# Moving the second layer norm's normalisation and transposes into the opening of the expert stage

**Profile.** How to read it: one execution, slowest core, us unless ns; L and a number is a source line. 1 busy time by engine, 2 the same in 40 slices (tenths; PEclk the granted TensorE clock), 3 DMA queues, 4 the chain that set the end, 5 groups by cost and what they waited for, 6 DMA issues and landing times.

```text
span 1624.1 us, 51948 instructions
## 1 busy us (share of the span) xinstructions
PE 1279.4 (79%) x19515; PEld 1046.8 (64%) x19515; DVE 1401.7 (86%) x5985; ACT 1064.7 (66%) x1634; POOL 575.1 (35%) x841
## 2 busy tenths in 40 slices
PE   3856799999999996116887987978888887988554
PEld 2534799999999996103444755755765765765543
DVE  5575699999999997885799989999999999999944
ACT  2765798898888983324346567577577577567634
POOL 0110000000000002601165766666666766666653
PEclk9965799999999998556665868786786788787767
DMA  7989221111212112211000000000000000000000
GB/s 185 164 206 261 89 89 47 64 72 46 89 46 89 46 46 75 78 56 35 1 1 1 15 15 2 16 15 2 16 15 2 16 15 2 16 13 3 15 14 8
DMA packets 36356, 80.61 MB, mean 50 GB/s; under 512 B 7515, under 2 KB 26510, under 8 KB 35981
## 3 DMA queue, kind: packets, MB, share of 16 engines
q1 hardware_dynamic: 27544, 53.27, 9.5%
q0 software_dynamic: 3744, 22.14, 7.1%
q10 hardware_dynamic: 4820, 1.85, 0.5%
HBM read 85.22 MB, written 13.95 MB: 61 GB/s over the span
## 4 chain that ended last, share of the span: by engine, by line
PE 18%; DVE 17%; issue 7%; ACT 7%; POOL 3%; POOLq 0%; DVEq 0%; ACTq 0%; DMA 0%
PE f_psz L72 4%; PE f_psb L1261 4%; PE f_psb L1251 3%; DVE f_idx L1485 3%; DVE f_zr L1474 2%; PE f_psq L72 2%; DVE f_idx L1480 2%; PE f_psz L1194 2%; PE f_pss L1168 2%; DVE f_top L1478 2%; DVE f_top L1470 2%; POOL f_ob L1663 2%; DVE f_oa L1536 1%; ACT f_near L1337 1%; ACT f_qT L1314 1%
## 5 line engine op out<-in xcount | busy, mean ns | idle before, releaser
L528 ACT ACTIVATE g_amask<-yT,g_nv 128x1664 fp8e4<-128x1664 f32 x256 | 407.4, 1670 | 49.5 <-PE g_acc L606 40.7
L606 PE MATMUL g_acc<-g_xo,g_amask 128*128 128x132 f16 (+1 forms) x3584 | 216.2, 216 | 3.0 <-DVE g_amask L577 2.8
L606 PEld LDWEIGHTS g_acc<-g_xo,g_amask 128*128 128x128 fp8e4 x3584 | 203.5, 96 | 3.4 <-DVE g_amask L577 3.0
L698 POOL TENSOR_SCALAR r_flag<-adjd 128x208 f32<-128x208 f32 x1 | 0.9, 933 | 494.1 <-POOLq L503 494.1
L606 PE MATMUL g_acc<-g_xo,adjT 128*128 128x66 f16 x4576 | 168.0, 193 | 7.5 <-DMA g_nv<-negv 7.5
L561 DVE TENSOR_SCALAR g_dmask<-yT,g_nv 128x1664 fp8e4<-128x1664 f32 x160 | 166.1, 1080 | 0.0
L606 PEld LDWEIGHTS g_acc<-g_xo,adjT 128*128 128x128 fp8e4 x4576 | 151.1, 97 | 8.3 <-DMA g_nv<-negv 8.3
L1251 PE MATMUL f_psb<-f_wob,f_oa 92*128 92x32 f16 x1664 | 90.6, 188 | 77.7 <-ACT f_oa L1341 40.1
L1251 PEld LDWEIGHTS f_psb<-f_wob,f_oa 92*128 92x128 f16 x1664 | 89.5, 104 | 80.6 <-issue 60.5
L577 DVE SCALAR_TENSOR_TENSOR g_amask<-g_amask,adjT 128x832 uint32<-128x832 uint32 x128 | 130.4, 1019 | 11.8 <-ACT g_amask L528 11.6
L606 PE MATMUL g_acc<-g_xo,g_dmask 128*128 128x132 f16 (+1 forms) x2176 | 134.9, 206 | 0.0
(11 more groups left out here) (263 smaller groups left out, 3311.5 us busy)
## 6 DMA issues: line engine op xcount, KB each, us to landing
yT<-in_adj POOLq DMA_DIRECT2D x25, 831.8 KB, 11.0
g_xo<-scratch_x SPq DMA_DIRECT2D x16, 858.0 KB, 6.0
yT<-scratch_u SPq DMA_DIRECT2D x16, 832.0 KB, 4.4
f_x<-scratch_x SPq DMA_DIRECT2D x26, 128.0 KB, 2.1
out<-f_x SPq DMA_DIRECT2D x25, 128.0 KB, 1.7
scratch_x<-wqT SPq DMA_DIRECT2D x6, 429.0 KB, 12.5
p_xs<-in_x SPq DMA_DIRECT2D x3, 768.0 KB, 7.9
r_xs<-in_x SPq DMA_DIRECT2D x3, 768.0 KB, 7.6
```

The costliest lines, as they stand in the source:

```text
L528: ins = s_.activation(buf[n][:, c, :], ub[s], ACT.Sign, bias=nv[s][:, UNIT * j + c:UNIT * j + c + 1], scale=-1.0, saturate=False)
L606: return t_.matmul(acc[s][:, b, at:at + cols], weights, moving, start=first, stop=False, skip_group_check=True)
```

**Timings so far.**

| What | Value |
|---|---|
| time, median of 3 runs | 1634.73 us (1628.9 to 1639.86) |
| profiled execution, its own time | 1626.33 us |
| its span | 1624.1 us |
| TensorE (PE) busy | 1279.4 us (79%) |
| VectorE (DVE) busy | 1401.7 us (86%) |
| ScalarE (ACT) busy | 1064.7 us (66%) |
| GpSimd (POOL) busy | 575.1 us (35%) |

**Computes.**

```python
x = x + gnn(layernorm(x), adj, ...)          # 3327 rows, 256 wide; attention over a graph, 8 heads
x = x + ffn(layernorm(x)[None], ...)[0]      # product-key experts, 8 heads

def layernorm(x, eps=1e-05):
    m = mean(x); v = var(x)
    return (x - m) / sqrt(v + eps)

# in ffn, with y the normalised rows:
q = y @ Wq.T + bq                            # then a layer norm of each head's 128
s0, s1 = l2norm(q0) @ l2norm(keys0).T, l2norm(q1) @ l2norm(keys1).T
top 16 of s0, top 16 of s1, top 16 of their sums -> 16 experts a head
out = sum over experts of gelu(y . down[e]) * softmax weight * up[e]
```

**Change tried.** The residual stage ends once the factors (mean and 1/deviation) are known. Normalising, transposing, evicting and subtracting each tile is done in the expert stage: three tiles ahead of the first queries, four between the queries of group 0, three after its statistics, eight between its scores, eight between the queries of group 1. Three PSUM banks and three buffers serve in turn, where there were four. On VectorE, tiles 0 to 17 stand ahead of all top-k work, and tiles 18 to 25 follow one top-k pair each. The router's weights are loaded by SyncE behind the first part of x instead of by ScalarE, and TensorE waits for the merge matrix after the opening. The tiles that must live on into the expert stage, and several of its buffers, lie in the memory of the adjacency matrix (arena).

```diff
 residual:
+                if n == 1:
+                    weights.loads(nc.sync)
...
-            for t in range(2):
-                normal(t, t)
-            with dve.Fori(0, (T - 2) // SL) as i:
-                for s in range(SL):
-                    normal(SL * i + s + 2, (s + 2) % SL)
-                    lows(SL * i + s, s)
...
-            weights.loads(s_)
...
+FIRST = (3, 4, 5, 6)
+SECOND = (7, 8, 9)
+THIRD = (10, 11, 12, 13, 14, 15, 16, 17)
+FOURTH = (18, 19, 20, 21, 22, 23, 24, 25)
 experts, tensor:
+                def turned(t):
+                    s = t % SL
+                    pe.wait_ge(S_["y"], t + 1)
+                    pe.wait_ge(S_["low"], t + 1)
+                    for c in range(KC):
+                        last = t_.transpose(ps_b[s][:, c * P:(c + 1) * P], y[s][:, c * P:(c + 1) * P], k.ident[:])
+                    last.then_inc(S_["tall"], 1)
...
+                            if tiles:
+                                turned(tiles[4 * t + h2])
...
+                for t in range(SL):
+                    turned(t)
+                pe.wait_ge(S_["low"], SL + G)
+                for n in range(H // 2):
+                    queries(0, range(2 * n, 2 * n + 2))
+                    turned(FIRST[n])
+                statistics(0)
+                for t in SECOND:
+                    turned(t)
+                deviations(0)
+                scores(0, THIRD)
+                for n in range(H // 2):
+                    queries(1, range(2 * n, 2 * n + 2))
+                    for t in FOURTH[2 * n:2 * n + 2]:
+                        turned(t)
+                statistics(1)
+                deviations(1)
+                scores(1)
+                pe.wait_ge(S_["low"], SL + T)
                 pe.wait_ge(S_["mgd"], 1)
-                for g in range(2):
-                    queries(g, range(H))
-                    statistics(g)
-                    deviations(g)
-                    scores(g)
 experts, scalar (in the same order, high(t) for turned(t)):
+                def high(t):
+                    act.wait_ge(S_["tall"], SL + t + 1)
+                    s_.activation(yT[0][:, :, t * P:(t + 1) * P], ps_b[t % SL][:, 0:D].rearrange("p (c n) -> p c n", c=KC), ACT.Copy).then_inc(S_["high"], 1)
 experts, vector:
+                def normal(t):
+                    dve.wait_ge(S_["tall"], t + 1)
+                    v.tensor_scalar(y[t % SL][:], rows.x[:, t, :], rows.mv[:, t, 0:1], rows.rstd[:, t:t + 1], ALU.subtract, ALU.mult).then_inc(S_["y"], 1)
+                def lower(t):
+                    dve.wait_ge(S_["high"], t + 1)
+                    at = slice(t * P, (t + 1) * P)
+                    v.tensor_tensor(yT[1][:, :, at], ps_b[t % SL][:, 0:D].rearrange("p (c n) -> p c n", c=KC), yT[0][:, :, at], ALU.subtract).then_inc(S_["low"], 1)
+                    if t + SL < T:
+                        normal(t + SL)
...
+                for t in range(SL):
+                    normal(t)
+                for t in range(FOURTH[0]):
+                    lower(t)
...
                 invert(0)
-                topk(0, range(U // 2))
+                for m in range(U // 2):
+                    topk(0, range(m, m + 1))
+                    if m < len(FOURTH):
+                        lower(FOURTH[m])
```

More of the change, by code:

```diff
@@ L645, in _, with residual @@
                         last.then_inc(free, 1)
-def residual(nc, ctx, x, identity, keep, scratch_x1, yT, weights):
+def residual(nc, ctx, x, keep, scratch_x1, weights, rows):
     sb = lambda n, s, d=FP32: ctx.enter_context(nc.sbuf_tensor(n, s, d))
@@ L655, in residual @@
     cut = [NB * n // PARTS * B for n in range(PARTS)] + [T]
-    ident = sb("r_ident", [P, P])
-    xs = sb("r_xs", [P, T, D])
+    xs, mv, rstd = rows.x, rows.mv, rows.rstd
     flag = sb("r_flag", [P, T, H])
@@ L660, in residual @@
     rec = sb("r_rec", [P, T, H])
-    hv = sb("r_hv", [P, T, D])
-    ng = sb("r_ng", [P, T, D])
+    hv, ng = rows.hv, rows.ng
     st = sb("r_st", [P, T, 6])
[L664 to L669, removed]
     relu = sem("r_relu")
-    in_id, zeroed, stored = sem("r_inid"), sem("r_z"), sem("r_stored")
+    zeroed, stored = sem("r_z"), sem("r_stored")
     in_x = [sem(f"r_inx{n}") for n in range(PARTS)]
-    fl, num, div, added, neg, ex, x1_done, stats, scales, std, y_done, tr, high, low = (
+    fl, num, div, added, neg, ex, x1_done, stats, scales, std = (
         sem("r_fl"), sem("r_num"), sem("r_div"), sem("r_added"), sem("r_neg"), sem("r_ex"), sem("r_x1"), sem("r_stats"), sem("r_scales"),
-        sem("r_std"), sem("r_y"), sem("r_tr"), sem("r_high"), sem("r_low"))
+        sem("r_std"))
     with nc.Block() as block:
@@ L685, in _ @@
                     sp.dma_start(xs[:, cut[n]:cut[n + 1], :], x[cut[n] * P:cut[n + 1] * P, :].rearrange("(t p) d -> p t d", p=P)).then_inc(in_x[n], 16)
-            sp.dma_start(ident[:], identity).then_inc(in_id, 16)
             for n in range(PARTS):
@@ L764, in _ @@
             dve.wait_ge(scales, 2)
[L766 to L776, removed]
-            for t in range(2):
-                normal(t, t)
-            with dve.Fori(0, (T - 2) // SL) as i:
-                for s in range(SL):
-                    normal(SL * i + s + 2, (s + 2) % SL)
-                    lows(SL * i + s, s)
-            for t in range(T - 2, T):
-                lows(t, t % SL)
         @block.scalar
@@ L809, in _ @@
             s_.activation(rstd[:], rstd[:], ACT.Sqrt).then_inc(std, 1)
[L811 to L818, removed]
         @block.tensor
         def _(pe):
-            t_ = nc.tensor
             weights.tensor(pe)
[L824 to L838, removed]
 class Keep:
@@ L1056, in router_weights, with experts @@
     return steps
-def experts(nc, yT, scratch_x1, merge, up, k, out):
+def experts(nc, yT, scratch_x1, merge, up, k, rows, out):
     with ExitStack() as ctx:
@@ L1066, in experts @@
         qq = sb("f_qq", [P, H, GT])
-        qh = sb("f_qh", [P, H, GT], FP16)
         ql = sb("f_ql", [P, H, GT], FP16)
@@ L1076, in experts @@
         fa2 = sb("f_fa2", [P, U, 2])
-        z = sb("f_z", [P, U, 2 * KEYS])
         zr = sb("f_zr", [P, 2, 2 * KEYS])
-        top = sb("f_top", [P, U, 2, TOP])
         idx = sb("f_idx", [P, U, 2, TOP], U16)
@@ L1093, in experts @@
         em = sb("f_em", [P, U, PAIRS], FP16)
-        wT = sb("f_wT", [2 * PAIRS, BLK, GT])
-        eT = sb("f_eT", [2 * PAIRS, BLK, GT], FP16)
         mg = sb("f_mg", [2 * PAIRS, 2, KR])
@@ L1102, in experts @@
         eb = sb("f_eb", [KR, KT * GT], U16)
-        oa = sb("f_oa", [KR, KT * GT // QUAD, EA, QUAD], FP16)
-        ob = sb("f_ob", [KR, EB, KT * GT], FP16)
-        near = [sb(f"f_near{n}", [KR, KT * GT], FP16) for n in range(2)]
+        SL = 3
+        oa = k.carve(0, [KR, KT * GT // QUAD, EA, QUAD], FP16)
+        z = k.carve(32768, [P, U, 2 * KEYS])
+        ob = k.carve(49152, [KR, EB, KT * GT], FP16)
+        wob = [k.carve(57344, [KR, EB, KT * GT], FP16), ob]
+        hh = k.carve(65536, [P, G, EB, P])
+        wT = k.carve(73728, [2 * PAIRS, BLK, GT])
+        eT = k.carve(77824, [2 * PAIRS, BLK, GT], FP16)
+        qh = k.carve(80384, [P, H, GT], FP16)
+        top = k.carve(84480, [P, U, 2, TOP])
+        y = [hh[:, 0, 2 * n:2 * n + 2, :].rearrange("p b n -> p (b n)") for n in range(SL)]
+        near = [eb[:].bitcast(FP16), sb("f_near", [KR, KT * GT], FP16)[:]]
         digit = sb("f_digit", [KR, BY_ACT + 1])
-        wob = [sb("f_wob0", [KR, EB, KT * GT], FP16), ob]
-        hh = sb("f_hh", [P, G, EB, P])
         x1 = sb("f_x1", [P, G, D])
@@ L1117, in experts @@
             "top", "pool", "csum", "esum", "sel", "arg", "expd", "wgtd", "masked", "mstep", "tr", "trout", "mrg", "whd",
-            "oh", "ostep", "ones0", "wlow", "near", "hot", "digit", "copied", "sct", "prod", "fin", "inner", "gelu", "res", "resd", "mgd")}
+            "oh", "ostep", "y", "tall", "high", "low", "ones0", "wlow", "near", "hot", "digit", "copied", "sct", "prod", "fin", "inner", "gelu", "res", "resd", "mgd")}
         in_up = sem("f_inup")
@@ L1182, in deviations, with scores @@
                     last.then_inc(S_["stdxT"], 1)
-                def scores(g):
+                def scores(g, tiles=()):
                     pe.wait_ge(S_["stdT"], g + 1)
@@ L1286, in _ @@
                 pe.nop().then_inc(S_["gelu"], 2 * QUAD)
-                pe.wait_ge(S_["mgd"], 1)
-                for g in range(2):
-                    queries(g, range(H))
-                    statistics(g)
-                    deviations(g)
-                    scores(g)
+                pe.nop().then_inc(S_["low"], SL)
+                pe.nop().then_inc(S_["tall"], SL)
+                for t in range(SL):
[17 more added lines that the diff above has]
+                pe.wait_ge(S_["low"], SL + T)
+                pe.wait_ge(S_["mgd"], 1)
                 pe.wait_ge(in_up, 16 * QUAD)
@@ L1333, in distance @@
                         act.wait_ge(S_["digit"], BY_ACT + 1)
```

(53 more changed lines are left out.)

**Estimate beforehand.** VectorE, almost always busy from top-k on, was taken as the bound: top-k at 731 + 3 + 35.6 + 9 = 778.6 us, 0.9 earlier, plus 5.4 more work, about 4 us later; 1,637 us expected, between 1,620 and 1,649.

**After the run.** Run time went up by 0.63%.

| | Before | After |
|---|---|---|
| time, median of 13 runs | 1632.84 us | 1644.17 us |
| lowest to highest | 1626.9 to 1643.7 us | 1639.67 to 1648.2 us |
| span of the profiled execution | 1624.1 us | 1644.1 us |

The ratio is 1.0063, with a 95% interval of 1.0046 to 1.0079: slower by 10.3 us (0.0063 x 1632.84), between 7.5 and 12.9 us. The two profiled executions lie 20 us apart, twice that, because that of the kernel before was one of its quickest runs and that of the kernel after one of its slower ones; so differences between these two traces are not taken as the cost before other runs have borne them out.

What follows compares the result with a forecast made beforehand.

Steps and rivals of the forecast that it cites:

- Loads on SyncE: Residual stage: SyncE issuing weight loads removes VectorE's 3.13 us wait for ScalarE's first exponential; expert stage could open near 731, not 756 us.
- First tiles 3 us: Opening of the expert stage: the first tiles, standing ahead of the first query, take about 3 us.
- 35.6 + 9 = 44.6 us: First query to end of group 0's scores: 35.6 us as before, plus 9 for 15 tiles (0.4, 0.5, 0.75 us each).
- Top-k begins 0.9 us earlier: VectorE's top-k of group 0 starts after tile 17 is lowered, at 778.6 us against 779.5 before.
- carries 5.4 us of tiles: Inside VectorE's first top-k: eight subtractions of 0.42 us and five normalisations of 0.41 add 5.4 us.
- The strongest way to end slower: Opening, three banks: tile round trips of 1.6 us or more don't overlap queries and scores; top-k 15 us later, 1,653 us.

**Why the forecast held, and what it did not see.**

The forecast was 1,637 us, about 4 us of it the change, within a range of 1,620 to 1,649; 1,644 us were measured, and the change cost 10.3. The time lies in the range and within 1%, but that is owed to the width of the range and not to the sum: the larger part of the loss has a cause that the forecast did not have.

**The main cause of the loss is a stall just behind the jump back of VectorE's loop, by the trace one of code loading, and not the moved work.** The change makes VectorE's program ahead of the loop 16 instructions longer. As the traces read, the loop then starts so that its first top-k instruction (a MAX8) is the last of a block, a piece of the program of 8 KB that one packet brings: after each of the four jumps back one instruction runs and VectorE stands for 1.8 to 2.0 us, on the chain that ended last. Twelve tiny memsets in VectorE's idle time, which only move the loop's start, took the time from 1.0063 to 1.0007 of the kernel before (0.9991 to 1.0022), and twelve turns of the loop from 737.7 to 730.2 us. Fifteen such memsets gave the kernel before the same stall, four times 1.6 to 1.7 us, and made it 0.30% slower (1.0015 to 1.0046). That the loss follows the place of the loop is shown by these two runs; that the stall is the load of the next block is read from the times of the packets. The Trainium skill, in "Runtime: NRT & Kernel Launch", section "Instruction fetch mechanics", says that a taken branch whose target is outside the loaded pages stalls until its page is fetched. The trace agrees, with 0.7 us at the jump in both kernels; that the block behind the target seems to be asked for only then, which costs up to 2.0 us more, is what these runs add.

Point by point:

- *Loads on SyncE: the 3.13 us of waiting go, and the expert stage opens near 731 us.* The mechanism was right, the size was not. The wait went, but the factors were ready only 1.1 us earlier counted from the start of the stage (93.7 against 94.9), 1.4 us with that part of the change alone, and as little as 0.3 against another trace of the kernel before (94.1). VectorE then runs beside GpSimd's additions for longer: with the loads alone moved, its 0.68 us addition of 512 columns still took 1.56 us at 682 us. With 1.27 us of idle time at the change of stages the first tile came at 734.6 us.
- *First tiles 3 us; from the first query 35.6 + 9 = 44.6 us to the end of the scores.* The first query came at 737.3 us and top-k at 780.3: 43.0 us. The total held, its parts only roughly: group 0's 32 small matmuls of the statistics took 6.7 us instead of 4.0, at a granted clock of 0.52 over that stretch, nearly all of it the lower level of 1.2 GHz, instead of 0.81 (just ahead of it TensorE had been busy for 4.9 of 7.2 us at 0.95, in the kernel before for 4.1 of 6.8 at 1.00); the tiles cost less than the forecast took. The stage opened 3.6 us later than the forecast and needed 1.9 less from there, so that top-k came near its forecast time is partly luck: two errors that cancelled.
- *Top-k begins 0.9 us earlier and carries 5.4 us of tiles.* It began 0.4 us earlier counted from the start of the stage (140.7 against 141.1; 142.2 in two variants of the kernel before) and took 43.0 us against 37.5: 5.5 more. One normalisation took 2.11 us instead of 0.41, as the GpSimd subtraction of 800.97 us (2.12 us) ran beside it; the others overlapped better than the forecast took. The selection of group 0 came 185.2 us after the start of the stage; in the kernel before it came at 179.3, and at 180.4 and 181.0 in the same two variants, which have its opening (fifteen memsets added; loads on SyncE). So the opening costs 4.2 to 5.9 us, as forecast.
- *Does that reach the end?* In part, at most. With the stall gone the upper end of the interval was 1.0022, 3.6 us, less than the opening's 4.2 to 5.9. With VectorE's work on tiles 18 to 25 left out as well, the ratio was 0.9987 instead of 1.0007: 3.3 us, its sign not clear of the noise. The stall is worth 5 us where it was put into the kernel before, and 9 where it was taken out of the one after. The 10.3 us split into 5 to 9 for the stall and the remainder for the opening; the exact share stays open.
- *The steady loop keeps its time.* This was never written down as a step; the sum took it for granted, and there it failed. The eight turns that hold the four jumps back took 61.1 us each in the kernel before (61.4 with its loads on SyncE), 62.2 in the changed kernel and 61.5 there with the stall gone.
- *The strongest way to end slower: tiles that do not overlap, top-k 15 us later.* It did not come: eight pairs of scores with a tile each took 21.2 us (759.3 to 780.5), against 17.2 without tiles in the kernel before (776.7 to 793.9), so about 0.5 us a tile where the forecast took 0.75. Tile 17 was lowered at 779.0, and top-k began at 780.3, not 15 us late.

Two runs that left tiles 18 to 25 out on TensorE, ScalarE and VectorE gained 7.7 us and more in the opening and lost it in the loop. There TensorE's program had become 23 instructions shorter and stalled at the loop's transposes, in the second of them four times 1.3 to 1.8 us; that this is why the gain was lost was not tested. They are no price of the tiles.

**What to carry to other kernels.**

When an edit ahead of a loop makes every turn, or every second one, a little longer, look at the first instructions behind the jump back for idle time that nothing in the profile explains, and move the loop's start by some instructions before blaming the edit. An experiment that leaves work out changes the length of that engine's program: keep the length, on every engine, or the run prices two things at once. And work that fills one engine's idle time gains nothing if what ended that idle time (here the queries and scores on TensorE) is made to wait for the same work.

**What the runs showed of the hardware.**

- A block of VectorE's program took about 1.9 us from its packet to the next instruction (1141.2 to 1143.2 and 1143.6 to 1145.5 us; that the packet is VectorE's is read from its time). How much of it is seen depends on how many instructions stand between the jump's target and the end of its block: three (one of them a MAX8, the others its wait) left 1.8 to 2.0 us, six (four of them MAX8) left 1.6 to 1.7, twenty-one left 0.19 to 0.30 at three of the four jumps. The packets of that queue were 8 KB (0.70 MB in 86).
- Some of VectorE's instructions are stretched beside one of GpSimd. A normalisation of 0.41 us took 1.78 to 2.11 us in each of three places where a GpSimd subtraction of 2.12 us ran beside it:

```profile
744.33 2.13 POOL L1602 TENSOR_TENSOR f_ql<-f_qT,arena 128x1024 f16<-128x1024 f32 x1 [61.06 <-ACT f_qq L1297]
749.26 2.12 POOL L1602 TENSOR_TENSOR f_ql<-f_qT,arena 128x1024 f16<-128x1024 f32 x1 [2.80 <-ACT f_qq L1297]
```

```profile
744.48 0.42 DVE L1545 TENSOR_TENSOR yT<-f_psb,yT 128x256 f16<-128x256 f32 x1 [2.13 <-ACT yT L1287]
744.82 1.79 DVE L1539 TENSOR_SCALAR arena<-arena 128x256 f32<-128x256 f32 x1
...
749.75 1.78 DVE L1539 TENSOR_SCALAR arena<-arena 128x256 f32<-128x256 f32 x1
```

The Trainium skill, in "Trainium Architecture — The Big Picture", section "What this means for kernel authors", says that the two engines share a port pair by an exclusive lock. The trace agrees: 744.82 + 1.79 = 746.61 us, just behind the end of GpSimd's at 746.46, while a subtraction of VectorE from PSUM kept its 0.42 us (744.48). Nor were the top-k's instructions stretched: beside the GpSimd subtraction of 787.38 us (2.12 us) four MAX8 took 0.89 us together, as elsewhere in that top-k.
